# Attention plus mixture of experts on one core: fp32 weighing in the last batch, a w2 stream with four buffers, seven early tiles, and a changed prologue and end

## The edit

- In the last batch the transposed probabilities stay fp32 in one copy, and so do the values: a unit weighs with 4 fp32 matmuls instead of 12 in f16, and DVE makes no low half of them.
- w1 is loaded two pieces earlier (four in the first batch), so none is left for the last batch. The first two pieces of w2 are loaded and split in the first batch, twelve in the last, through four stage buffers, and two behind it.
- The early tiles are seven, with ScalarE making all their high halves. The rows of tile 0 are transposed inside the last batch, and `hidden(0)` comes ahead of the output product; the remaining steps of attention and the three plans are spread from there to tile 7.
- Prologue: 110 matmuls on a constant tile ahead of the work, four banks for the first steps, and DVE instead of POOL for the low halves of ctx and x.
- End: `back(NT - 2)` comes ahead of `hidden(NT - 1)`, and the last tile's back product, bias, gate and add go by halves of 128 rows.

The diff, cut:

```diff
-SCALAR_HIGH = (1, 2)
-EARLY_TILES, SINGLE_TILES = 5, 3
-LATE_TILES, MIXED_TILES, PAIRS = 20, 7, 4
+SCALAR_HIGH = range(7)
+EARLY_TILES, SINGLE_TILES = 7, 3
+LATE_TILES, MIXED_TILES, PAIRS = 18, 7, 4
...
-        pT_hi = [take(S * 2, F16) for _ in range(2)]
-        pT_lo = [take(S * 2, F16) for _ in range(2)]
+        pT = [take(S * 4) for _ in range(2)]
+        pT_hi, pT_lo = ([both.bitcast(F16)[:, i * S:(i + 1) * S] for both in pT] for i in range(2))
...
+        z_next = [wqo[:, i * DC * TILE:(i + 1) * DC * TILE].rearrange("p (c n) -> p c n", c=DC) for i in range(2)]
+        w2_stage = [stage[0][:, :], stage[1][:, :], late[:, 0:1024], late[:, 1024:2048]]
+        w2_first = [late[:, 2048:3072], zr_stage]
...
+        v_last = v_y[:, :].rearrange("p (j h d) -> p j h d", j=NT_TOK, h=HEADS)
...
-        bank_m = [psum[:, i, :] for i in (6, 7)]
+        bank_m = [psum[:, i, :] for i in (6, 7, 4, 5)]
...
+        LAST_O_NORM = (5, 9, 13)
+        LAST_W2_HIGH = {0: (2,), 2: (3,), 3: (4,), 4: (5,), 5: (6,), 6: (7,), 11: (8,), 12: (9,), 13: (10,), 14: (11, 12)}
+        LAST_W2_LOW = {1: (2,), 3: (3,), 4: (4,), 5: (5,), 6: (6,), 7: (7,), 12: (8,), 13: (9,), 14: (10, 11)}
+        FIRST_W2 = {13: 0, 14: 1}
...
-        FIRST = numbered(["k0", "k1", "xT0", "xT1", "q0", "q1", "v0", "v1"], 0, 0, 0, 0)
+        FIRST = numbered(["k0", "k1", "xT0", "xT1", "q0", "q1", "v0", "v1"], 0, 0, 0, 0, banks=4)
...
+        def w1_pieces(b):
+            return range(4) if b == 0 else range(2 * b + 2, min(2 * b + 4, PIECES))
...
+        def w2_buffer(n):
+            return w2_first[n] if n < SPARE_PIECES else w2_stage[(n - SPARE_PIECES) % 4]
+        def z_parts(j):
+            return z_next if isinstance(j, int) and j == 1 else (z_hi, z_lo)
+        def turn_bank(j):
+            return bank_o[0] if isinstance(j, int) and j <= SINGLE_TILES else bank_z
...
+        WARMING = 110
...
             def load_w2(n):
-                if n < 2:
-                    sp.wait_ge(stage_lo, PIECES - 1 + n)
+                if n < 4:
+                    sp.wait_ge(stage_lo, PIECES - 3 + n)
+                elif n == 4:
+                    sp.wait_ge(side_mm, [step.n for step in steps_of(B - 2) if step.name == "xT1"][0] + 1)
+                elif n == 5:
+                    sp.wait_ge(side_mm, [step.n for step in steps_of(B - 1) if step.name == "oT1"][0] + 1)
                 else:
-                    sp.wait_ge(w2_lo_done, n - 1)
-                sp.dma_start(stage[n % 2][:, :].rearrange("p (c d) -> p c d", d=D), w2_v[n]).then_inc(stage_in[n % 2], 16)
+                    sp.wait_ge(w2_lo_done, n - 3)
+                sp.dma_start(w2_buffer(n).rearrange("p (c d) -> p c d", d=D), w2_v[n]).then_inc(w2_in[(n - 2) % 4], 16)
...
-            ctx_low(0)
-            for step in FIRST:
-                if step.turned:
-                    turned_low(step)
...
-                w1_scale(b * 2, 0)
-                w1_scale(b * 2 + 1, 1)
-                if final:
+                else:
                     residual(b - 1)
-                    w1_low(b * 2, 0)
-                    w1_low(b * 2 + 1, 1)
-                    scatter(b - 2)
+                    scatter(b - 2, (0,))
+                for n in w1_pieces(b)[:2]:
+                    w1_scale(n, n % 2)
...
+                if b == B - 2:
+                    pool.wait_ge(pv_mm, b * UNITS)
+                    pool.memset(v_last[:, :, :, HD:HDS], 1.0).then_inc(values_one, 1)
...
-            add_rows(0, 0, acc_dram[:, :])
+            for j in range(SINGLE_TILES):
+                add_rows(j, j % 2, acc_dram[:, :])
             scatter(B - 1)
-            add_rows(1, 1, acc_dram[:, :])
-            with pool.Fori(0, (PAIR_FIRST - 2) // 2) as i:
-                add_rows(i * 2 + 2, 0, acc_dram[:, :])
-                add_rows(i * 2 + 3, 1, acc_dram[:, :])
+            add_rows(SINGLE_TILES, SINGLE_TILES % 2, acc_dram[:, :])
...
+            add_rows(NT - 2, 0, out_v)
+            pool.wait_ge(y_added, 32 * (NT - 1))
+            for s in range(2):
+                pool.wait_ge(y_done, NT + s)
+                settle(pool)
+                pool.indirect_dma_start(out_v, bass.IndirectOffsetOnAxis(ap=y_idx[1][:, s:s + 1], axis=0),
+                                        y_out[1][:, s, :], None, compute_op=ALU.add).then_inc(y_added, 16)
...
+                    act.activation(pT[t] if final else pT_hi[t], bank_t[t], ACT.Copy).then_inc(pT_hi_done, 1)
+                    if final and u == UNITS - 1:
+                        rows_high(0)
+                        w2_high(PROBS - 1)
...
-                    if final and 0 <= u - W2_FIRST_UNIT < AFTER_EVEN:
-                        w2_high(u - W2_FIRST_UNIT)
+                            act.activation(w1_hi[:, n * H:(n + 1) * H], stage[n % 2][:, :], ACT.Copy).then_inc(stage_hi, 1)
+                    if first and u in FIRST_W2:
+                        w2_high(FIRST_W2[u])
+                    if final:
+                        for n in LAST_W2_HIGH.get(u, ()):
+                            w2_high(n)
...
             act.wait_ge(tables, 1)
-            rows_high(0)
+            w2_high(PROBS)
             side(LAST["oT0"], B - 1, last)
             side(LAST["oT1"], B - 1, last)
-            w2_high(AFTER_EVEN)
-            w2_high(AFTER_EVEN + 1)
             rows_high(1)
+            w2_high(TURNS)
+            act.wait_ge(w2_lo_done, PROBS)
             gelus(0)
-            w2_high(AFTER_EVEN + 2)
-            w2_high(AFTER_EVEN + 3)
+            hidden_high(0)
+            gelus(1)
+            rows_high(2)
+            hidden_high(1)
             normalise_z(B - 1, range(NT_TOK))
+            gelus(2)
             side(LAST["zT0"], B - 1, last)
             side(LAST["zT1"], B - 1, last)
-            w2_high(AFTER_EVEN + 4)
-            rows_high(2)
-            gelus(1)
-            hidden_high(1)
+            rows_high(3)
+            hidden_high(2)
+            gelus(3)
+            hidden_high(3)
+            rows_high(4)
+            gelus(4, high_between=True)
+            hidden_high(4, (2,))
+            rows_high(5)
+            hidden_high(4, (3,))
             gap(B - 1)
-            rows_high(3)
-            gelus(2)
-            hidden_high(2)
-            rows_high(4)
-            gelus(3)
             def tile(j, late=False):
-                gelus(j + 1, late)
+                gelus(j + 1, late, scalar_takes_high(j + 1))
+                if scalar_takes_high(j + 1):
+                    hidden_high(j + 1, (2,))
                 rows_high(j + 2)
-
-            tile(3)
+                if scalar_takes_high(j + 1):
+                    hidden_high(j + 1, (3,))
...
+                pe.wait_ge(pT_hi_done if exact else pT_lo_done, g + 1)
+                if exact and u == 0:
+                    pe.wait_ge(values_one, 1)
                 cols, pairs = slice(h * HDS, (h + 1) * HDS), []
                 for k in range(S // P):
                     keys = slice(k * P, (k + 1) * P)
-                    pairs += three(pT_hi[t][:, keys], pT_lo[t][:, keys], v_hi[par][:, k, h, :], v_lo[par][:, k, h, :])
+                    pairs += [(pT[t][:, keys], v_last[:, k, h, :])] if exact else three(pT_hi[t][:, keys], pT_lo[t][:, keys], v_hi[par][:, k, h, :], v_lo[par][:, k, h, :])
                 products(bank_o[j % 2][:, cols], pairs).then_inc(pv_mm, 1)
...
+            pe.wait_ge(dve, 1)
+            for _ in range(WARMING):
+                pe.matmul(bank_t[0][:, 0:P], ones[:, :], ones[:, :], start=True, stop=True)
...
+                    if final and u == UNITS - 2:
+                        pe.wait_ge(on_done, B * NT_TOK - 1)
+                        rows_turn(0, 0)
...
+            def back_in_chunks(j, e):
+                pe.wait_ge(y_done, j - 1)
+                for s in range(2):
+                    for hc in range(HC):
+                        if s == 0 and hc % 2 == 0:
+                            pe.wait_ge(h_lo_done, j * 4 + hc // 2 + 1)
+                        rows = slice(hc * TILE + s * P, hc * TILE + (s + 1) * P)
+                        hi, lo = (bass.ds(e * (2 * HC * D) + low * HC * D + hc * D, D) for low in range(2))
+                        last = products((bank_y[1], bank_z)[s][:, 0:D], three(h_hi[j % 2][:, rows], h_lo[j % 2][:, rows], arena16[:, hi], arena16[:, lo]),
+                                        hc == 0, hc == HC - 1)
+                    last.then_inc(y_mm, 1)
...
             pe.wait_ge(stage_lo, PIECES)
-            pe.wait_ge(on_done, B * NT_TOK - 1)
-            rows_turn(0, 0)
-            finish("oT0", "oT1", "out0", "out1")
+            rows_turn(1, 1)
+            finish("oT0", "oT1")
             hidden(0, expert_of(0))
-            rows_turn(1, 1)
+            finish("out0", "out1")
             hidden(1, expert_of(1))
-            finish("zT0", "zT1")
             rows_turn(2, 0)
             back(0, expert_of(0), 0)
-            finish("logits")
             hidden(2, expert_of(2))
-            finish("prefix")
```

(149 more changed lines are left out.)

163 lines of the change are left out of this document (95 added, 68 removed).

## The computation

```python
# x (8, 512, 256), ctx (8, 512, 192), 4 heads of 64, E = 8 experts, hidden H = 1024, top 2 of 8
q, k, v = ln(x) @ Wq.T, ctx @ Wk.T, ctx @ Wv.T
x = x + tanh(g_xattn) * (softmax(q k.T / 8) v @ Wo.T + bo)
z = ln(x)
probs = softmax(ln(z, router scale, bias) @ router_w.T + router_b)
gates = top 2 of probs, divided by their sum
y_e = gelu(ln(z, scale_e, bias_e) @ w1_e.T + b1_e) @ w2_e.T + b2_e
x = x + tanh(g_ffn) * sum_e gates_e * y_e
```

## The kernel as it stood

| what | value |
|---|---|
| median of 3 runs | 807.28 us (806.82 to 808.42) |
| profiled execution: its time / its span | 808.5 us / 806.8 us |
| busy of the span: PE, DVE, ACT, POOL | 709.1, 609.9, 439.2, 376.9 us |
| first transpose of probabilities (PE, line 1052) on the chain | 37.7 us |
| first count of rows (line 1463, unit 0 of the last batch) on the chain | 305.6 us |
| last normalisation of attention (lines 1535 and 1537) on the chain | 360.9 to 361.6 us |
| last piece of PE on the chain ends | 788.8 us |

### One profiled run, no edit

How to read it: one execution, slowest core, us unless ns; L and a number is a source line. 1 busy time by engine, 2 the same in 40 slices (tenths; PEclk the granted TensorE clock), 3 DMA queues, 4 the chain that set the end, 5 groups by cost and what they waited for, 6 DMA issues and landing times.

```text
span 806.8 us, 22680 instructions
## 1 busy us (share of the span) xinstructions
PE 709.1 (88%) x7172; PEld 582.9 (72%) x7173; DVE 609.9 (76%) x1465; ACT 439.2 (54%) x887; POOL 376.9 (47%) x339
## 2 busy tenths in 40 slices
PE   3699999999989987656789899999999999999993
PEld 1367777766666765444678788888898888888983
DVE  3478999989898978785588877767777777777771
ACT  3288989889888885753634333344333333333330
POOL 4263657879797879425053332232314332223333
PEclk9699999999999998767899999999999999999997
DMA  6524436372737173665244222552374322232322
GB/s 181 147 71 135 125 106 161 123 200 93 206 95 197 61 198 97 185 199 168 88 140 94 47 44 50 146 136 63 54 223 73 59 49 48 48 50 42 52 27 26
DMA packets 68718, 86.89 MB, mean 108 GB/s; under 512 B 7200, under 2 KB 61728, under 8 KB 68448
## 3 DMA queue, kind: packets, MB, share of 16 engines
q1 hardware_dynamic: 55120, 67.63, 29.0%
q0 software_dynamic: 13520, 18.23, 13.2%
HBM read 44.25 MB, written 29.00 MB: 91 GB/s over the span
## 4 chain that ended last, share of the span: by engine, by line
PE 52%; DVE 13%; POOL 11%; ACT 10%; issue 9%; DMA 3%; DVEq 1%; ACTq 0%; SPq 0%; POOLq 0%
PE psum L968 47%; POOL expert_rows L680 3%; PE psum L1052 2%; ACT arena L835 2%; POOL stage L670 2%; DMA stage<-in_w2T 2%; DVE late L1573 1%; ACT arena L849 1%; PE psum L1117 1%; DVE arena L1400 1%; POOL arena L638 1%; DVE neg_max L1527 1%; PE psum L992 1%; DVE v_z L1556 1%; POOL arena L688 1%
## 5 line engine op out<-in xcount | busy, mean ns | idle before, releaser
L968 PE MATMUL psum<-v_z,w_hi 128*128 128x256 f16 (+1 forms) x1280 | 193.2, 264 | 12.7 <-DVE v_z L1562 7.4
L968 PE MATMUL psum<-arena,late 128*128 x1728 | 196.1, 274 | 7.7 <-DVE v_y L1599 3.3
L905 ACT ACTIVATE late<-psum,b_s 128x256 f32<-128x256 f32 (+1 forms) x320 | 124.3, 451 | 132.5 <-PE psum L968 131.9
L968 PEld LDWEIGHTS psum<-arena,late 128*128 128x128 f16 x1728 | 169.4, 98 | 28.9 <-issue 8.6
L968 PE MATMUL psum<-v_z,w_lo 128*128 128x256 f16 x512 | 140.5, 274 | 0.0
L968 PEld LDWEIGHTS psum<-v_z,w_hi 128*128 x1280 | 119.8, 98 | 27.3 <-issue 14.9
L748 POOL DMA_INDIRECT out<-v_y,y_idx x40 | 64.3, 1607 | 146.3 <-DVE v_y L1599 101.9
L748 POOL DMA_INDIRECT acc_rows<-v_y,y_idx x32 | 53.6, 1674 | 147.0 <-DVE v_y L1599 129.9
L1573 DVE TENSOR_TENSOR late<-late 128x512 f16<-128x512 f32 x144 | 99.3, 693 | 4.7
L1400 DVE TENSOR_TENSOR arena<-psum,arena 128x512 f16<-128x512 f32 x128 | 87.5, 684 | 17.6 <-ACT arena L849 16.9
L835 ACT ACTIVATE arena<-psum,neg_max 128x512 f32<-128x512 f32 x128 | 88.2, 689 | 17.1 <-DVE neg_max L1527 17.1
(11 more groups left out here) (225 smaller groups left out, 1152.1 us busy)
## 6 DMA issues: line engine op xcount, KB each, us to landing
arena<-arena SPq DMA_DIRECT2D x96, 128.0 KB, 2.3
rows_r<-expert_rows SPq DMA_DIRECT2D x32, 260.0 KB
stage<-in_w1T SPq DMA_DIRECT2D x16, 512.0 KB
stage<-in_w2T SPq DMA_DIRECT2D x16, 512.0 KB
arena<-in_x SPq DMA_DIRECT2D x8, 512.0 KB, 3.9
late<-in_x SPq DMA_DIRECT2D x8, 512.0 KB, 4.8
acc_rows<-late SPq DMA_DIRECT2D x8, 512.0 KB, 3.2
arena<-in_ctxT SPq DMA_DIRECT2D x8, 384.0 KB, 4.9
```

The source lines that it names most:

```text
L905: last = act.activation(hid[:, m, cols], bank_h[m][:, cols], ACT.Gelu, bias=b1_s[:, bass.ds(e * HC + 2 * m + i, 1)], scale=1.0 / W_SCALE)
L968: last = pe.matmul(dst, a, b_, start=start and i == 0, stop=stop and i == len(pairs) - 1)
```

## A guess before measuring

The prediction took different bounds by stage: PE from tile 4 on, DVE fullest in the last batch, with gains where PE waits. It summed 807.3 - 13 - 11 - 8 - 2.5 = 772.8, said 773 us, range 758 to 788.

## On the chip

Faster: a run takes 4.7% less time than it did.

The changed kernel takes 770.0 us (median of 4 runs, 766.93 to 771.01) against 807.25 us: a ratio of 0.953, with a 95% interval of 0.9501 to 0.9559. The forecast was 773 us. The profiled execution has a span of 768.0 us, 38.8 us less than before.

What follows compares the result with a forecast made beforehand.

Steps and rivals of the forecast that it cites:

- First tiles: From the last normalisation on: fewer w2 pieces, seven early tiles and ScalarE's high halves should give back 11 us.
- Last batch: From the first count to the last normalisation, 56 us before: less DVE work and earlier w2 loads take 13 us off.
- The 16 subtractions of 0.68 us: In the last batch, where DVE is the fullest engine: the change removes them, 11 us of DVE.
- the chain stands still for pieces of w2: In the last batch, the chain of waits stops for w2 pieces of 3.7 us each; the change loads w2 further ahead.
- Prologue: At the start: warmed matmuls and DVE's subtractions in place of POOL's gain 8 us, with some extra first-batch work.
- the extra work of the first batches: Some extra work for the first batch, taken as included in the 8 us gained at the start.
- End: At the end, the last add waits 3.65 us for the one before it; the change gains 2.5 us.
- Steady tiles: From tile 4 on PE is nearly always busy, 332 of 340 us, and the change leaves that stage alone.
- The way to a slower kernel: PE stays at half clock in seven early tiles, each up to 10 us more: about 825 us; slower has chance 0.03.

## Looking back

### Why the prediction was right, and which of its steps were not

The time, 770.0 us, lay 3 us from the forecast of 773 and well within 758 to 788. That it came so near was in part luck: the errors of its terms went both ways, 11 us too little for the first tiles against 3 and 4.5 us too much for the last batch and the prologue.

**Main cause.** The profiled execution of the changed kernel is 38.8 us shorter, and 22.0 us of that lie between the end of attention and tile 10 of the experts. The largest part of them comes from the order in which the tail of attention is mixed with the first tiles. With only the later steps (normalisation, logits, routing, prefix) put back between tiles 0 and 2, tile 10 was finished 9.8 us later against the last exponential, and the kernel took 8.6 us more. With only tile 0 prepared behind the last batch and the output product ahead of its hidden product, the figures were 13.2 and 11.6 us. Both leave PE the same matmuls.

Until tile 2, PE was idle for 20.7 us before the change and for 5.7 us after it; with the later steps put back it was idle for 15.7 us, with tile 0 behind for 12.6. The waits that went are seen in the traces. Before, PE waited 5.0 us for ScalarE's first gelu, which stood behind the rows of tile 1 in ScalarE's order; with tile 0 behind, this wait came back with 4.5 us. It waited 3.3 and 1.4 us for DVE, which had routing and plan ahead of the work for the tiles; with the later steps put back, these came back with 3.0 and 1.5 us, and 5.5 us for the normalised rows (1.2 before). Other waits of before went with other parts of the change: 3.2 us for low halves of the f16 weighing and 2.6 us for a low half of w2. The Trainium skill, Perfetto Trace Analysis, Optimization Strategy, advises to interleave regimes that have different contended engines and to make the dependencies behind a gap start sooner. The traces agree, with 20.7 and 5.7 us of idle time.

How the 22.0 us divide is not shown: undone one by one, all five parts together cost 32.9 us in that stretch, so they overlap, and no run undid both orders. What seven early tiles instead of five are worth was not run either; from tile 2 to tile 10 the change gained nothing (1.2 us less).

**First tiles: predicted 11 us, measured 22.** This was the term most wrong. The prediction added up what 36 tiles and the steps would need on PE, 410 us from the last normalisation of attention on, found 18 us lost of the 428, and took 11 of them as regained, for fewer w2 pieces, seven early tiles and ScalarE's high halves. In fact nearly all of it came back: from the last normalisation to the end of PE's work the changed kernel took 409.4 us (349.7 to 759.1), where before had taken 432.4 (361.6 to 794.0). The order itself, which the diff shows, had no price in the sum. ScalarE's high halves alone are worth 4.4 us, measured with those of five tiles given back to DVE.

**Last batch: predicted 13 us, measured 10.** From the first to the last exponential the gain is 9.9 us; up to the last normalisation, where the prediction ended this stage, it is 8.3. The mechanism was half right. The 16 subtractions of 0.68 us were counted as 11 us, but with f16 weighing put back the batch grew by 3.9 us, of which 1.4 can be chance, and the whole kernel by 1.5 us, which the intervals don't part from none. The step that "the chain stands still for pieces of w2" failed: with all 14 of these transfers taken out of the kernel before, it gained 3 us, and its last batch took 52.0 us instead of 52.45. The transfers on the chain there covered work of DVE that was due anyway; without the transfer that work is the chain. In the changed kernel, where DVE has less to do, transfers do count: with two buffers instead of four it took 6.7 us more, 3.7 of them in the last batch by the traces. What the rest of the 10 us is made of (w1 out of the batch, POOL's new order) was not run by itself and stays open.

**Prologue: predicted 8 us with the first batch's extra work in it, measured 8.1 and then 4.6 given back, so 3.5.** The first exponential comes at 28.7 instead of 36.8 us. Most of this is there when the product for the queries starts, at 15.1 instead of 21.8 us: the product for the keys ahead of it starts 2.4 us earlier, with DVE in POOL's place, and takes 2.6 instead of 5.1 us behind the constant matmuls, and the rest is DVE's subtractions in place of POOL's. The product for the queries itself is hardly faster (4.4 us instead of 5.3): the granted clock is 0.50 again from 16 to 18 us, after PE was idle from 13.2 to 15.1 us. Which of the three changes to the prologue is worth what was not run. The step that failed is the extra work of the first batches, which the prediction took as included in its 8 us and the kernel paid for on top.

The lead over the kernel before grows to 9.7 us in the middle of batch 0 and then falls by 6.2 us by unit 5 of batch 1. In that stretch the chain goes through the fourth piece of w1, a transfer of 5.66 us and POOL's scaling of 2.78 us that ScalarE waits for in its order. It also goes through ScalarE's and DVE's splits of the first w2 pieces. From 68 to 72 us the granted clock is 0.50, behind 8 us in which PE was busy for 4.2: two matmuls of 512 columns take 0.85 us at 69 us and 0.43 us at 76 us. The Trainium skill, TensorE: Matmul & The Clock Gate, Back-to-back issue gap, gives 512 / 1.2 = 427 ns for an isolated one at the lower level of the clock (1.2 GHz) and about 216 ns at the higher (2.4 GHz); the trace agrees with 425 and 215 ns. That the fourth piece of w1 and the w2 pieces are the cause is read from the chain; no run took them away.

**End: predicted 2.5 us, measured 3.3.** The last add still waits for the one before it (3.61 us on the chain), but PE's end is followed by 8.9 us instead of 12.8 (759.1 to 768.0, before 794.0 to 806.8).

**Steady tiles: predicted unchanged, measured so.** PE is busy for 333.2 of 340 us there, and was for 332.2 before the change.

**The way to a slower kernel** was that PE would stay at half clock in seven early tiles. It entered them so, with a granted clock of 0.65 from 340 to 350 us, but did not stay: PE was busy without a gap from 350 to 383 us, and the granted clock was 0.68 from 350 to 355 us and 1.00 from 355 to 420. The 825 us for that case was also added up wrongly: seven tiles at up to 10 us more each on 773 would be about 843.

Undone one by one the parts cost 1.5 (weighing), 6.7 (buffers), 4.4 (high halves), 8.6 (later steps) and 11.6 us (tile 0), 32.8 together, beside the 9.9 + 22.0 = 31.9 us that the last batch and the first tiles gained. That does not show that the parts are independent. Each cost is known to 3 to 4 us, and all five share the error of the changed kernel's own ratio. By the traces the same five kernels lose 43.2 us in these two stages, so that the parts overlap there.

### What to carry to other kernels

Where one regime ends and the next begins, look at each step of the tail as a round trip through the engines, and give TensorE a product that doesn't depend on it to work on meanwhile; prepare the first operand of the new regime while the old one still runs. Price such an order by TensorE's idle time in that stretch, from the last event of the old regime, not by the load of the engines. A transfer in the chain of waits can be worth much less than its length, as here, where 12.6 us of transfers on the chain gave back 3: before more buffers are counted as a gain, ask what that engine would do without the wait.

### What the runs showed of the hardware that was not expected

The fp32 weighing costs TensorE more busy time than the three f16 products, and the granted clock was higher with it. The groups by form, of the changed kernel and of the one with f16 weighing, from the first exponential of the last batch to 13 us behind the last one (records, shapes, then busy us, mean ns of one, idle us before):

```profile
L1051 PE MATMUL psum<-v_y,arena 128*128 128x65 f32 x128 | 18.8, 299 | 0.0
```

```profile
L1046 PE MATMUL psum<-v_y,arena 128*128 128x65 f16 x192 | 11.7, 225 | 10.6 <-DVE arena L1504 10.6
```

The 64 fp32 matmuls stand as 128 records with 18.8 us of busy time, the 192 in f16 with 11.7 us. PE was busy for 35.6 of 42.6 us of the last batch at a granted clock of 0.92 with fp32, and for 33.4 of 46.5 us at 0.80 with f16. Whether the fuller PE or the missing waits for DVE's low halves (10.6 us of idle time ahead of the f16 group, none ahead of the fp32 one) kept the clock up, these two runs can't part.
